# The last group's route inside the mixture's first tiles, and the lower left block of a 32x32 inverse in eight pieces

## The diff under test

Part one: the lower left 16x16 block of the inverse (rows 16 to 31, columns 0 to 15) is no longer made row by row but as two block products, each in four pieces of a product and a reduce, at eight slots. The products are written over `n_c`.

Part two: the route of the last of the eight groups leaves the loop ahead of each mixture, and its steps stand in the mixture's first tiles, at the tile numbers `TAIL_...`. The early table now covers 16 tiles and is made from the groups before the last two; the scatters of the last two groups are waited for at tile 16, and the eight fills are spread over four tiles. The late table is made in five parts in tiles 5 to 9. Buffers of the linear recurrence and the delta rule get other places in the memory, and many slot numbers of the loop change.

```diff
-    N_EARLY = 8
+    N_EARLY = 16
...
-        prod2 = prod_all[:, :].rearrange("p (m l) -> p m l", m=SUB)
+        corner = prod_all[:, 0:SUB * SUB].rearrange("p (m l) -> p m l", m=SUB)
+        prod2 = n_c[:, :, :, :].rearrange("p n h j -> p (n h j)")
...
-        A_RV = 19
-        A_RK = 28
+        A_RV = 24
+        A_RK = 24
...
+        B_SECOND = (16, 18, 22, 25, 26, 28, 29, 32)
...
-        R_SEND = (25, 23, 32, 33)
+        R_SEND = (26, 27, 31, 30)
...
-        TABLE_AT = 2
+        TAIL_ROWS, TAIL_TURN, TAIL_LG, TAIL_RANK, TAIL_SEND, TAIL_TABLE, TAIL_FILL = 0, 1, 2, 3, 2, 5, 9
+        W_LIN = 6
...
-                    sp.wait_ge(s("d_x"), GPB * B)
+                    sp.wait_ge(s("d_inv"), B)
                 else:
-                    sp.wait_ge(s("l_x"), GPB * (B + 1))
+                    sp.wait_ge(s("r_took"), B)
...
-                sent(0, (m + 1) * B // 2)
-                sent(1, (m + 1) * B // 2 - 1)
+                for p in range(2):
+                    sent(p, (m + 1) * B // 2 - 1)
                 for t in range(t0, t0 + NT):
                     b, nb = t % XB, blocks_of(t)
-                    if t - t0 == fill_at:
-                        fill_ends()
+                    if 0 <= t - t0 - TAIL_FILL < E // 2:
+                        for k in range(2):
+                            fill_end(2 * (t - t0 - TAIL_FILL) + k)
...
             for i in range(-3, B + 1):
-                for t in range(SLOTS):
+                for t in range(SLOTS if i < B else R_Y):
...
+                    k = t - m * NT - TAIL_SEND
+                    if 0 <= k < BPB // 2:
+                        for n in range(2):
+                            send((m + 1) * B - 1, 2 * k + n)
...
-                    if i < SUB:
-                        ins = ve.tensor_tensor(prod[:, :, 0:i, 0:i], diagonal_blocks(t_p, i, "ml"),
-                                               bc(diagonal_blocks(n_p, i, "row"), 2, i), ALU.mult)
-                    else:
-                        ins = ve.tensor_tensor(prod2[:, :, 0:i], t_p[:, 0:SUB, 0:i],
-                                               n_p[:, i:i + 1, 0:i].to_broadcast([P, SUB, i]), ALU.mult)
...
+                k = B_SECOND.index(t) if t in B_SECOND else -1
+                if 0 <= k < 4 and step == 0:
+                    m0, n = 4 * k, SUB - 4 * k
+                    ch.wait(marks["row"])
+                    marks["prod"] = ch.mark(ve.tensor_tensor(
+                        prod2[:, 0:4 * SUB * n].rearrange("p (m l j) -> p m l j", m=4, l=SUB),
+                        bc(n_p[:, SUB:C, m0:SUB], 1, 4), bc(t_p[:, m0:m0 + 4, m0:SUB], 2, SUB), ALU.mult))
+                if 0 <= k < 4 and step == 1:
+                    m0, n = 4 * k, SUB - 4 * k
+                    ch.wait(marks["prod"])
+                    marks["row"] = ch.mark(ve.tensor_reduce(
+                        corner[:, m0:m0 + 4, :], prod2[:, 0:4 * SUB * n].rearrange("p (m l j) -> p m l j", m=4, l=SUB), AXX, ALU.add))
+                if 4 <= k < 8 and step == 0:
+                    r0, n = 4 * (k - 4), 4 * (k - 4) + 4
+                    ch.wait(marks["row"])
+                    marks["prod"] = ch.mark(ve.tensor_tensor(
+                        prod2[:, 0:4 * SUB * n].rearrange("p (m i l) -> p m i l", m=SUB, i=4),
+                        bc(t_p[:, SUB:SUB + n, SUB + r0:SUB + r0 + 4].rearrange("p l i -> p i l"), 1, SUB),
+                        bc(corner[:, :, 0:n], 2, 4), ALU.mult))
...
-                if t == R_VAR + 1 and g == B - 1:
+                if t == R_VAR + 1 and g == B - 2:
                     ve.wait_ge(s("p_out"), 16 * N_PREP)
                     early_table(0)
...
+                    if t - t0 == TAIL_LG:
+                        choose((m + 1) * B - 1)
+                    if t - t0 == TAIL_RANK:
+                        weigh((m + 1) * B - 1)
+                        place((m + 1) * B - 1)
+                        route_ends(m)
+                    if 0 <= t - t0 - TAIL_TABLE < 5:
+                        route_table(m, t - t0 - TAIL_TABLE)
...
+                    if t - t0 == TAIL_TURN:
+                        route_turn(last, (0,))
+                    if t - t0 == TAIL_LG:
+                        route_logits(last)
+                    if t - t0 == TAIL_RANK:
+                        route_ranks(last)
                     if t >= t0 + 2:
                         back(t - 2)
                     if t0 < t <= t1:
                         down(t - 1)
+                    if t - t0 == TAIL_TURN:
+                        route_turn(last, (1,))
```

More of the change, by code:

```diff
@@ L195, in hybrid_kernel @@
         hl = sb1("hl", [2, HID], F32R)
+        kn = sb1("kn", [3, BPB, KW])
+        R = sb1("R", [2, BPB, HEADS, RH])
+        qT = sb1("qT", [3, CG, P])
+        gp = sb1("gp", [3, BPB, HEADS, C])
+        t_c = sb1("t_c", [BPB, HEADS, C])
+        wk = sb1("wk", [2, 2, KW])
+        wT = sb1("wT", [2, CG, P])
+        kqm = sb1("kqm", [CG, 2, 2, P])
         yT = sb1("yT", [2, 2, Q, 3 + P])
@@ L227, in hybrid_kernel @@
         oq = sb1("oq", [2, 2, HEADS * DV])
+        u = sb1("u", [2, BPB, HEADS * DV])
+        gs = sb1("gs", [4, BPB, HEADS * DV])
         o = sb1("o", [2, BPB, HEADS * DV])
@@ L270, in hybrid_kernel @@
         hidf = sb("hidf", [2, HC, GT])
[L271 to L275, removed]
+        seq_ctx = ExitStack()
+        seq = seq_ctx.enter_context(nc.sbuf_tensor("seq", [P, 6, B, 1 + P], F32))
         l_kv, l_u1, l_u2, l_k0, l_k1, l_dec = (seq[:, k] for k in range(6))
         l_k = (l_k0, l_k1)
-        rs1 = lin_ctx.enter_context(nc.sbuf_tensor("rs1", [P, 2 * L], F32))
-        l_oT = lin_ctx.enter_context(nc.sbuf_tensor("l_oT", [P, 2, GT], F32))
-        lin_ctx.close()
+        rs1 = seq_ctx.enter_context(nc.sbuf_tensor("rs1", [P, 2 * L], F32))
+        seq_ctx.close()
         fin_ctx = ExitStack()
@@ L283, in hybrid_kernel @@
         fin_ctx.close()
+        hidh = sb("hidh", [2, HC, GT], F32R)
+        hidl = sb("hidl", [2, HC, GT], F32R)
         wb = sb("wb", [XB, WB], F32R)
@@ L308, in hybrid_kernel @@
         carry = sb("carry", [B])
+        lin = sb("lin", [4, L])
+        l_yT, l_r0, l_r1, l_x = (lin[:, k, :] for k in range(4))
+        l_r = (l_r0, l_r1)
+        l_oT = sb("l_oT", [2, GT])
         wblob = nc.dram_tensor("wblob", [E, P, WB], F32, kind="Internal").ap()
@@ L334, in hybrid_kernel @@
         L_VAR = 7
-        L_RSTD = 7
+        L_RSTD = 8
         L_Y = 9
-        L_T = 17
-        L_CONV = (29, 32)
-        L_H = (33, 36)
+        L_T = 19
+        L_CONV = (30, 34)
+        L_H = (33, 34)
         A_PROJ = 0
         A_SQ = 7
-        A_SS = 10
-        A_NORM = 14
-        A_KN = 21
-        A_RV = 19
-        A_RK = 28
-        A_KQT = (20, 26)
-        A_GRAM = (34, 35, 37, 38)
+        A_SS = 9
+        A_NORM = 13
+        A_KN = 20
+        A_RV = 24
+        A_RK = 24
+        A_KQT = (22, 26)
+        A_GRAM = (34, 35, 36, 40)
         B_INV = 1
+        B_SECOND = (16, 18, 22, 25, 26, 28, 29, 32)
         B_TC = 34
-        UW = ((35, 38), (8, 20))
-        WT = ((39, 41), (11, 25))
+        UW = ((35, 38), (9, 18))
+        WT = ((36, 41), (11, 22))
         C_AT = (2, 11, 24, 29)
@@ L355, in hybrid_kernel @@
         C_KV = 2
-        C_S = 3
+        C_S = 2
         C_PV = 2
-        C_O = 4
+        C_O = 6
         P_SQ = (30, 1)
         P_SS = (30, 0)
-        P_POW = (28, 0)
+        P_POW = (27, 0)
         P_GATE = (30, 3)
         P_O = (33, 5)
-        P_T = (35, 6)
-        P_X = (37, 9)
+        P_T = (35, 5)
+        P_X = (36, 9)
         R_VAR = 10
[L367 to L371, removed]
+        R_RSTD = 13
+        R_Y = 14
+        R_T = 17
+        R_LG = 18
+        R_CHOOSE = 18
         R_TANH = 17
-        R_RANK = 19
-        R_WEIGH = 18
+        R_RANK = 21
+        R_WEIGH = 21
         R_PLACE = 23
-        R_SEND = (25, 23, 32, 33)
+        R_SEND = (26, 27, 31, 30)
         SLOTS = 42
@@ L472, in sm, with fill_end @@
                     return s(f"moe_{name}")
[L474 to L479, removed]
+                def fill_end(e):
+                    if e == 0:
+                        sp.wait_ge(sm("ends"), m + 1)
+                    end = sp.value_load(end_u[0:1, e:e + 1], min_val=0, max_val=SPARE - HT)
+                    sp.dma_start(xs[bass.ds(end, HT), :].rearrange("(p j) c -> p j c", j=HB), bc(filler[:, :], 1, HB))\
+                        .then_inc(sm("filled"), 16)
                 def entry(row, t):
@@ L495, in sent @@
                     sp.wait_ge(sm(f"sent{p}"), 16 * 2 * BPB * groups)
-                t0, ahead, fill_at = m * NT, 2, 4
+                t0, ahead = m * NT, 2
                 if m == 0:
@@ L516, in moe_sync @@
                         sp.wait_ge(sm("filled"), 16 * E * (m + 1))
-                        sent(1, (m + 1) * B // 2)
+                        for p in range(2):
+                            sent(p, (m + 1) * B // 2)
                         if m == 0:
@@ L674, in _ @@
```

(101 more changed lines are left out.)

24 lines of the change are left out of this document (4 added, 20 removed).

## The computation

```
x = x + delta_rule_attention(norm(x))     # 4 heads, a recurrence over chunks
x = x + mixture(norm(x))                  # 8 experts, the best 2 of each token
x = x + linear_recurrence(norm(x))
x = x + mixture(norm(x))                  # the same experts again

# delta rule, one chunk:
A = tril(kb @ k.T, -1)
U = solve_triangular(eye + A, v*b - kb @ S, lower=True)
o = q @ S + tril(q @ k.T) @ U ;  S = S + k.T @ U

# mixture:
logits = x @ router_w.T                   # the two largest are kept, softmax over them
h = gelu(x @ w_fc[e] + b_fc[e]);  y = h @ w_proj[e] + b_proj[e]
```

## Baseline

| what | value |
|---|---|
| time, median of 3 runs | 1500.07 us (1498.42 to 1503.52) |
| the profiled execution's own time | 1501.17 us |
| its span in the trace | 1499.1 us |
| busy: TensorE, VectorE, ScalarE, GpSimd | 1010.0, 1150.6, 686.7, 789.5 us |
| 300 to 360 us (delta rule): VectorE busy | 53.82 of 60 us |
| 1360 to 1400 us (mixture): TensorE busy, granted clock | 40.00 of 40 us, 1.00 |
| 630 to 650 us: TensorE busy, granted clock | 8.63 of 20 us, 0.50 |
| 1170 to 1205 us: TensorE busy, granted clock | 13.29 of 35 us, 0.55 |
| reduces of the second half of the inverse (L789) | 69.7 us in 128 instructions, mean 545 ns |

### Its profile

One profiled execution on the slowest core, in us unless ns is written; L12 is line 12 of the kernel. 1 busy time (PEld: TensorE's weight loads), 2 busy tenths in 40 slices (PEclk: granted clock), 3 DMA queues, 4 the chain that ended last, 5 costly groups with the idle time before them and its releaser, 6 DMA issues.

```text
span 1499.1 us, 33118 instructions
## 1 busy us (share of the span) xinstructions
PE 1010.0 (67%) x11963; PEld 743.7 (50%) x11963; DVE 1150.6 (77%) x3327; ACT 686.7 (46%) x1510; POOL 789.5 (53%) x668
## 2 busy tenths in 40 slices
PE   4446858677684546269999983655454459999970
PEld 1224545454454435157888871333222348888850
DVE  1198998888999874376888864999999767887855
ACT  2334344352433212146777853544344146877740
POOL 3232246565465443545666662166777755666660
PEclk9768859586685655578999995767766579999985
DMA  4011001111111100157878743011111357888739
GB/s 127 22 42 45 24 29 50 39 60 36 42 55 33 48 24 16 31 213 254 273 267 280 267 151 116 28 58 62 64 36 36 106 182 259 272 271 279 257 128 336
DMA packets 78625, 184.33 MB, mean 123 GB/s; under 512 B 16735, under 2 KB 44826, under 8 KB 68224
## 3 DMA queue, kind: packets, MB, share of 16 engines
q1 hardware_dynamic: 51280, 142.04, 28.3%
q0 software_dynamic: 17280, 35.70, 6.9%
q10 hardware_dynamic: 9904, 4.49, 1.1%
HBM read 131.20 MB, written 52.79 MB: 123 GB/s over the span
## 4 chain that ended last, share of the span: by engine, by line
PE 45%; DVE 30%; POOL 7%; issue 7%; ACT 5%; DMA 3%; SPq 2%; POOLq 0%; DVEq 0%; ACTq 0%
PE ps L1489 5%; PE ps L1697 4%; PE ps L1698 4%; PE ps L1699 4%; PE ps L1709 4%; PE ps L1711 4%; PE ps L1710 4%; DVE seq L1133 3%; POOL rn L607 2%; PE ps L1685 2%; DVE prod L781 2%; POOL xs L624 2%; PE ps L1630 2%; DVE t_p L789 2%; PE ps L1719 2%
## 5 line engine op out<-in xcount | busy, mean ns | idle before, releaser
L624 POOL DMA_INDIRECT xs<-ysc,slot_u x256 | 277.3, 1083 | 226.7 <-DVE slot_u L904 153.9
L662 POOL DMA_INDIRECT res<-orow,idt x284 | 296.0, 1042 | 175.8 <-DVE orow L1069 103.8
L1061 DVE TENSOR_TENSOR hidl<-hidf,hidh 128x512 fp32r<-128x512 f32 (+1 forms) x320 | 200.2, 634 | 37.9 <-ACT hidh L1369 31.6
L1367 ACT ACTIVATE hidf<-ps,wb 128x512 f32<-128x512 f32 (+1 forms) x320 | 198.8, 655 | 3.9 <-PE ps L1699 2.1
L1697 PE MATMUL ps<-yTh,wb 128*128 128x512 f32 (+1 forms) x320 | 128.1, 400 | 0.0
L1709 PE MATMUL ps<-hidh,wb 128*128 128x512 f32 (+1 forms) x320 | 124.7, 390 | 0.0
L1698 PE MATMUL ps<-yTl,wb 128*128 128x512 f32 (+1 forms) x320 | 121.2, 379 | 0.0
L1699 PE MATMUL ps<-yTh,wb 128*128 128x512 f32 (+1 forms) x320 | 121.1, 378 | 0.0
L1711 PE MATMUL ps<-hidh,wb 128*128 128x512 f32 (+1 forms) x320 | 118.2, 369 | 0.0
L1710 PE MATMUL ps<-hidl,wb 128*128 128x512 f32 (+1 forms) x320 | 118.0, 369 | 0.0
L607 POOL TENSOR_TENSOR rn<-ss,neg_half 128x64 f32<-128x64 f32 x8 | 86.3, 10792 | 37.8 <-DVE ss L730 37.8
(11 more groups left out here) (257 smaller groups left out, 2586.7 us busy)
## 6 DMA issues: line engine op xcount, KB each, us to landing
wb<-wblob SPq DMA_DIRECT2D x80, 1032.0 KB
xt<-xs SPq DMA_DIRECT2D x62, 288.0 KB, 5.8
wblob<-hl SPq DMA_DIRECT2D x16, 512.0 KB, 3.0
fin<-res SPq DMA_DIRECT2D x14, 512.0 KB, 10.5
hidf<-res SPq DMA_DIRECT2D x10, 512.0 KB, 4.1
res<-orow,idt POOLq DMA_INDIRECT x284
xs<-ysc,slot_u POOLq DMA_INDIRECT x256
rs<-res SPq DMA_DIRECT2D x8, 512.0 KB, 4.7
```

The costliest lines, as they stand in the source:

```text
L624: pool.indirect_dma_start(xs[:, :], bass.IndirectOffsetOnAxis(slot_u[:, g % 2, k, n:n + 1], 0), ysc[:, g % 2, n, :], None).then_inc(s(f"mo ...
L662: pool.indirect_dma_start(res[m][:, :], bass.IndirectOffsetOnAxis(idt[:, t % IR, j:j + 1], 0), orow[:, t % OR, j, :], None, bounds_check=2 ...
L1061: ve.tensor_tensor(hidl[:, t % 2, c, 0:n], hidf[:, t % 2, c, 0:n], hidh[:, t % 2, c, 0:n].bitcast(F32), ALU.subtract)\
L1367: ins = act.activation(hidf[:, t % 2, c, 0:n], ps[:, c, 0:n], ACT.Gelu_apprx_tanh, bias=b_col)
```

## On the chip

The edit saved 5.0% of the run time.

| what | before | after |
|---|---|---|
| time, median of 4 runs | 1500.61 us (1498.42 to 1503.52) | 1425.73 us (1421.67 to 1427.69) |
| ratio | | 0.9496, 95% interval 0.9467 to 0.9526 |
| profiled execution's own time, and its span | 1501.17, 1499.1 us | 1421.67, 1419.9 us |
| busy: TensorE, VectorE, ScalarE, GpSimd | 1010.0, 1150.6, 686.7, 789.5 us | 996.3, 1131.7, 685.8, 789.5 us |
| mean granted clock of TensorE | 0.777 | 0.796 |

The kernel is faster by 75 us.

A forecast was written before the change was run, and what follows sets the result against it. VectorE was taken to bound the chunked stage and TensorE both mixtures, with a serial head between. Gains of 22 us (inverse), 17 us (first head) and 22 us (second head) sum to 61 us: 1439 us, range 1412 to 1468.

The forecast's parts named there:

- The first head: Start of the first mixture: 30 us lost between last residual and fifth tile's turn, of which 17 us would be gained.
- allowance for the clock: First mixture's first tiles: they would run at a lower TensorE clock, which lowers the gain to 17 us; not sized separately.
- The second head's 22 us: Start of the second mixture: 38 us lost before the fifth tile's turn, of which 22 us would be gained.
- 15 us for what has to stay on the path: Second mixture's start: the residual, the variances and the woven matmuls keep some 15 us of the 38 us lost.
- The term of the inverse: Chunked stage: block pieces save VectorE 30 us over eight groups; 22 us counted, since GpSimd's scatters at the end stay.
- The way to the other side: Woven steps and chunked stage: engines wait for one another, coarser pieces delay the recurrence, 1510 us; chance of slower 0.05.
- The other half of that forecast: Chunked stage: the inverse's coarser pieces hold up the chunk recurrence; part of the 1510 us case, chance of slower 0.05.
- eight fills ahead of one load: First mixture's start: with the serial route, these fills cause the 30 us lost; no size of their own.

## Looking back

### Why the prediction was right, and where its sizes were off

The forecast was 1439 us, 61 us gained, out of three terms: 22 us for the inverse in the chunked stage, 17 us for the head of the first mixture and 22 us for that of the second. Measured were 1425.7 us, 75 us gained, within the stated range of 1412 to 1468. The span is told here in stretches: the chunked stage up to its last residual, from there to the first addition of the first mixture's results, and from there to the last such addition of the second mixture.

**The main cause is the serial head of both mixtures.** With the last group's route, the tables and the fills moved into the tiles, but the inverse and the slot numbers of the loop as before, the kernel took 1456.9 us against 1502.1, 45 of the 75 us. In the trace of before TensorE executed 151 matmuls (products and turns) in the 60 us behind the last residual of the chunked stage, in that of after 267. It had waited, 627 to 690 us in the kernel before:

```profile
PE ps L1685 <- DMA xt<-xs: 8.9, 1, 8.9
PE ps L1622 <- ACT ysc L1189: 6.0, 1, 6.0
PE ps L1639 <- DVE hit L872: 3.1, 1, 3.1
PE ps L1685 <- DVE yTl L1038: 2.7, 1, 2.7
PE ps L1622 <- ACT yTf L1300: 1.5, 1, 1.5
PE ps L1630 <- ACT yTf L1300: 0.7, 1, 0.7
```

That is 22.9 us, and 32.3 us in the second mixture's head (1177 to 1240 us, behind the linear recurrence's last residual). In the 63 us behind the same two residuals the kernel with the moved route alone waits 6.7 and 8.9 us, the changed kernel 5.6 and 9.1 us. So some 40 of the 44 us that the moved route gained in the two mixtures' stretches are waits that are gone. Of the 55 us of before, 25 were waits for loads of rows (18 of them for the load behind the eight fills), and 30 were waits for the route's steps or a tile's split rows. The forecast took this gain from the chain: the time from the last residual (in the second mixture from the last slots of the group before the last) to the fifth tile's turn, less three tiles at their running pace. That was sound: its two terms, 17 and 22 us, make 39, and the moved route alone gained 20.6 and 23.4 us in the second and third stretch.

**The first head was sized too low, by an allowance for the clock.** The forecast had 30 us lost there and took off 7 us for the woven matmuls; its 17 us leave some 6 us for first tiles at a lower clock. Without that allowance it would have been 23 us. With the moved route alone the stretch shrank by 20.6 us, in the whole change by 24.5. The old head had held more time at the lower clock than the new one: in the kernel before the granted clock was 0.50, the level of 1.2 GHz, from the last residual at 627 until 655 us, and again from 675 to 680 us, after 5 us without a matmul; in the changed kernel it was 0.98 to 1.00, the level of 2.4 GHz, from 605 us on, 10 us after the last residual. So there was little to take off for the clock. This is read from the traces; no run changed the clock alone. Why the whole change gained 3.9 us more there than the moved route alone is not shown: the 60 us behind the last residual have a mean granted clock of 0.91 in both, and 267 against 257 matmuls.

**The second head's 22 us came out, with a loss that the forecast only lumped in.** It allowed 15 us for what has to stay on the path, off 38 us (which leaves 23, not 22). The trace shows a part that need not stay: the early table is made on VectorE behind the last group's recurrence (4.7 us), and the load of the first rows, which waits for it behind the weights of two tiles, takes 6.9 us. A table made earlier in that last turn was not tried.

**The term of the inverse was mis-sized twice, and that its 22 us lie between the two results is luck.** The forecast priced the pieces at the rows' cost per element, 30 us of VectorE's time, and counted 22 of it for the stage, because the last group's scatters on GpSimd stay. That reason holds: from the start of the last inverse to the last residual the changed kernel takes 120.4 us, the kernel before 123.8. The price does not: measured were 21.3 us of busy time. The multiplication of the second block product takes 1927 ns for 1024 elements, the other three kinds of instruction 1218 to 1220. Over all its pieces it takes 40.0 us; at the 26.2 us of the first block's multiplication the saving would have been 35 us, an estimate. Yet the stage ended 32.8 us earlier.

The step that failed is the conversion from busy time to the stage's time: it left out what VectorE waits for, and the new slot numbers (the places of the steps in the loop). The pieces alone, at the old slots, brought 8.8 us (1493.4 against 1502.1). In 244 us, some four turns of the loop, VectorE had waited 18.2 us before; with the pieces alone it reached its steps before GpSimd and TensorE had finished theirs and waited 23.8 us, with the new numbers as well 10.0 us. A turn of the loop took 60.9, 60.2 and 56.9 us. The new slot numbers alone cost about 6 us (1462.6 with the rows kept, 1456.9 with the rows and the old numbers). Together, pieces and numbers brought some 30 us. Putting half of the numbers back cost 12 us (route and output step) or 20 us (norms, projections, chunks). That every single new number matters is not shown, nor where the new numbers alone lose their 6 us.

**The way to the other side was partly there, and was covered.** The forecast named a kernel of 1510 us in which the in-order engines wait for one another at each woven step. Waits of TensorE in the kernel after, 594 to 654 us:

```profile
PE ps L1735 <- DVE yTl L1071: 3.8, 1, 3.8
PE ps L1672 <- ACT yTf L1339: 1.8, 1, 1.8
```

Only 5.6 us are lost there: 3.8 ahead of the second tile's turn, while VectorE still had the last residual and its variances to do, and 1.8 between the two halves of the route's turn. The row writes did wait behind the sixteen scatters: VectorE waited 9.6 us for them between 595 and 760 us, and the chain runs over GpSimd from about 637 to 702 us. TensorE lost next to nothing by it, as its windows from 635 to 675 us show; those from 675 to 715 us are alike (19.64 to 20.00 us busy). The columns are the window, its length, busy us and instructions of TensorE, its weight loads, VectorE, ScalarE and GpSimd, the granted clock, the DMA share and GB/s:

```profile
635.00:655.00 20.00, 20.00 (x101) 16.35 (x100) 19.27 (x49) 13.89 (x24) 13.67 (x13) 1.00 0.78 252
655.00:675.00 20.00, 20.00 (x103) 16.51 (x102) 19.19 (x51) 14.82 (x26) 15.54 (x15) 1.00 0.98 330
```

Some 101 matmuls in 20 us are what full tiles do (99 in the kernel before, 688 to 708 us). The four buffers of result rows held while GpSimd worked off its queue. The other half of that forecast, coarser pieces that hold up the chunk recurrence, is what the pieces at the old slots showed in part: the wait at the recurrence's state grew from 0.2 to 3.1 us in 244 us.

**Of the fills the place seems to have mattered more than the spreading.** The forecast counted eight fills ahead of one load among the losses of the old head, and TensorE did wait 8.9 and 9.4 us for that load in the two mixtures. Issued all together but at the tenth tile, they cost 4 us over both mixtures against the spread ones (the intervals of the two ratios overlap). The issues were not hidden there: in the one execution profiled, 7 us slower than the median of its kernel, TensorE waited 4.0 and 3.8 us for the load behind them. No run left them together at the fifth tile in the changed kernel.

### What to carry to other kernels

A serial chain between two stages is worth about its length, less what must be done in it anyway, when the next stage has work that doesn't depend on it: here 39 us were forecast so and 44 measured. Count the instructions of the engine that bounds the next stage in a window right behind the last result, and its waits there. In a software pipeline with fixed slots, the busy time saved on the busiest engine bounds the gain on neither side: here 21 us saved gave 9 us with the old order and, together with a new one, some 30. After such a saving, read that engine's waits again, beside those of before, and move the steps whose producers it has overtaken.

### What the runs showed of the hardware

Two multiplications on VectorE with the same number of elements took 1927 and 1218 ns for 128x1024 fp32. The slow one reads a block of `t_p` transposed, its innermost step 32 elements (128 bytes) apart; the fast one (the first block product) reads both inputs with neighbouring elements innermost. The Trainium skill says in "SBUF — State Buffer", in the section "Door 1: The DMA port swizzle", that SBUF works in lines of 16 bytes and that each access which crosses to a new line pays a penalty. The two rows fit that; the two also differ in how their inputs are repeated, and no run here changed the step alone, so the cause is argued and not shown.
